# Shared expert's second product in four banks, and routing weights that travel with the rows

## What was changed

It has two parts. In the first, the shared expert's second product is computed for all 8 tiles over the first 128 inner units, and then for all over the last 48, into four PSUM banks with two tiles each; VectorE adds two tiles at a time. In the second, each token's normalized weight, times 0.5, is written behind its pair number as a 258th element of the row and is scattered with it. In the expert loop VectorE copies it out of the row (slot_w), and ScalarE applies it as the scale of its copy of the expert's result. The closing sum is then a plain add of four tiles at a time.

```diff
-        rows = sb("rows", [TT, 2, NT, D + 1])
+        rows = sb("rows", [TT, 2, NT, D + 2])
...
+        SHARED = (0, 5, 6, 7)
...
# SyncE, expert loop
-                    sp.wait_ge(pair_ready, e + 1)
+                    sp.wait_ge(pair_ready, 2 * e + 2)
...
# GpSimd, before the scatter
             pool.wait_ge(steps, 28)
+            pool.wait_ge(w_ready, 1)
...
# TensorE
             shared_part(1)
+            pe.wait_ge(steps, 22)
+            shared_out = lambda t: ps[SHARED[t // 2]][0:TT, t % 2 * D:(t % 2 + 1) * D]
+            for t in range(NT):
+                pe.matmul(shared_out(t), hs[0][:, t * TT:(t + 1) * TT], w2a[:, E, :], start=(t % 2 == 0), stop=False,
+                          skip_group_check=True)
             pe.wait_ge(sh_steps, 8)
             for t in range(NT):
-                if t >= 2:
-                    pe.wait_ge(sh_added, t - 1)
-                pe.matmul(ps[5 + t % 2][0:TT, 0:D], hs[0][:, t * TT:(t + 1) * TT], w2a[:, E, :], start=True, stop=False)
-                pe.matmul(ps[5 + t % 2][0:TT, 0:D], hs[1][0:FB, t * TT:(t + 1) * TT], w2b[:, E, :],
-                          start=False, stop=True).then_inc(sh_out, 1)
-            pe.wait_ge(sh_added, NT)
+                mm = pe.matmul(shared_out(t), hs[1][0:FB, t * TT:(t + 1) * TT], w2b[:, E, :], start=False, stop=True,
+                               skip_group_check=True)
+                if t % 2 == 1:
+                    mm.then_inc(sh_out, 1)
+            pe.wait_ge(sh_added, NT // 2)
...
# ScalarE, expert loop
+                    act.wait_ge(pair_ready, 2 * e + 2)
...
-                    act.activation(ye[1 - i][:, :], bY[1 - i][:, 0:D], ACT.Copy, scale=0.5).then_inc(y_ready, 1)
+                    act.activation(ye[1 - i][:, :], bY[1 - i][:, 0:D], ACT.Copy,
+                                   scale=slot_w[:, e:e + 1] ...).then_inc(y_ready, 1)
...
# VectorE, end of the router
-            dve.tensor_tensor(a3(w), a3(w), den[:, :].unsqueeze(1).broadcast_to([TT, 2, NT]), ALU.mult).then_inc(side, 1)
+            dve.scalar_tensor_tensor(out=rows[:, :, :, D + 1], in0=a3(w), scalar=0.5,
+                                     in1=den[:, :].unsqueeze(1).broadcast_to([TT, 2, NT]), op0=ALU.mult,
+                                     op1=ALU.mult).then_inc(w_ready, 1)
...
-            for t in range(NT):
-                dve.wait_ge(sh_out, t + 1)
-                dve.scalar_tensor_tensor(out=g.x[:, t, :], in0=ps[5 + t % 2][0:TT, 0:D], scalar=0.5, in1=g.x[:, t, :],
-                                         op0=ALU.mult, op1=ALU.add).then_inc(sh_added, 1)
+            for m in range(NT // 2):
+                dve.wait_ge(sh_out, m + 1)
+                xs = g.x[:, 2 * m:2 * m + 2, :]
+                dve.scalar_tensor_tensor(out=xs, in0=ps[SHARED[m]][0:TT, :].rearrange("p (a n) -> p a n", a=2), scalar=0.5,
+                                         in1=xs, op0=ALU.mult, op1=ALU.add).then_inc(sh_added, 1)
...
# VectorE, expert loop, after the copy of the pair number
+                    dve.tensor_copy(slot_w[:, n:n + 1] ..., xe[i][:, D + 1:D + 2]).then_inc(pair_ready, 1)
...
# VectorE, closing sum
-            for t in range(NT):
+            for n in range(2):
+                tiles = slice(4 * n, 4 * n + 4)
+                dve.wait_ge(gathered[n], 32)
                 for k in range(2):
-                    dve.wait_ge(gathered[t // 4], 32)
-                    if t or k:
-                        dve.wait_ge(summed, 2 * t + k)
-                    dve.scalar_tensor_tensor(out=g.x[:, t, :], in0=yg[:, k, t, :], scalar=w[:, k, t:t + 1],
-                                             in1=g.x[:, t, :], op0=ALU.mult, op1=ALU.add).then_inc(summed, 1)
+                    if k:
+                        dve.wait_ge(summed, 2 * n + 1)
+                    dve.tensor_tensor(g.x[:, tiles, :], g.x[:, tiles, :], yg[:, k, tiles, :], ALU.add).then_inc(summed, 1)
```

More of the change, by code:

```diff
@@ L2028, in phase_moe @@
         ps_, valid, base, sidx = [sb(n, [TT, 2, NT]) for n in ("pcol", "valid", "base", "sidx")]
-        su, slot_pair = sb("su", [TT, 2 * NT], U32), sb("slot_pair", [P, E], U32)
-        rows = sb("rows", [TT, 2, NT, D + 1])
+        su, slot_pair, slot_w = sb("su", [TT, 2 * NT], U32), sb("slot_pair", [P, E], U32), sb("slot_w", [P, E])
+        rows = sb("rows", [TT, 2, NT, D + 2])
         FB = FF - P
@@ L2033, in phase_moe @@
         w2a, w2b = sb("w2a", [P, E + 1, D]), sb("w2b", [FB, E + 1, D])
-        xe = [sb(f"xe{i}", [P, D + 1]) for i in range(2)]
+        xe = [sb(f"xe{i}", [P, D + 2]) for i in range(2)]
         xeT, ye = [[sb(f"{n}{i}", [P, 2 * P]) for i in range(2)] for n in ("xeT", "ye")]
@@ L2044, in phase_moe @@
         shared_in = N("shared_in")
-        rows_ready, scattered, pair_ready = N("rows_ready"), N("scattered"), N("pair_ready")
+        rows_ready, scattered, pair_ready, w_ready = N("rows_ready"), N("scattered"), N("pair_ready"), N("w_ready")
         gathered = [N("gathered0"), N("gathered1")]
@@ L2113, in _ @@
             for e in range(E):
-                pool.wait_ge(pair_ready, e + 1)
+                pool.wait_ge(pair_ready, 2 * e + 2)
                 pool.wait_ge(y_ready, e + 1)
@@ L2243, in step @@
                     act.wait_ge(y_psum, e + 1)
+                    act.wait_ge(pair_ready, 2 * e + 2)
                     if from_(n, 5):
                         act.wait_ge(y_stored[1 - i], 16 * (pair - 2 + i))
-                    act.activation(ye[1 - i][:, :], bY[1 - i][:, 0:D], ACT.Copy, scale=0.5).then_inc(y_ready, 1)
+                    act.activation(ye[1 - i][:, :], bY[1 - i][:, 0:D], ACT.Copy,
+                                   scale=slot_w[:, e:e + 1] if isinstance(e, int) else slot_w[:, bass.ds(e, 1)]).then_inc(y_ready, 1)
             s = stages(step)
@@ L2354, in step @@
                                     xe[i][:, D:D + 1]).then_inc(pair_ready, 1)
+                    dve.tensor_copy(slot_w[:, n:n + 1] if isinstance(n, int) else slot_w[:, bass.ds(n, 1)],
+                                    xe[i][:, D + 1:D + 2]).then_inc(pair_ready, 1)
                     dve.wait_ge(xT_psum, n + 1)
@@ L2650, in build @@
         g.vdram = nc.dram_tensor("vdram", [B, P, NK * H * (HD0 + 1)], F32).ap()
-        g.xbuf = nc.dram_tensor("xbuf", [E * CAP + 2 * T, D + 1], F32).ap()
+        g.xbuf = nc.dram_tensor("xbuf", [E * CAP + 2 * T, D + 2], F32).ap()
         g.ypairs = nc.dram_tensor("ypairs", [2 * T + E * CAP, D], F32).ap()
@@ L2747, in laid_out @@
     a["pair"] = (np.arange(2)[None, :, None] * T + token).astype(np.float32)
-    a["empty"] = np.zeros((E * CAP, D + 1), np.float32)
+    a["empty"] = np.zeros((E * CAP, D + 2), np.float32)
     a["empty"][:, D] = 2 * T + np.arange(E * CAP)
```

## What the kernel has to compute

```python
scores = jnp.sqrt(jax.nn.softplus(xt @ gate_w.T))
_, idx = jax.lax.top_k(scores + gate_b, K)                 # K = 2
w = jnp.take_along_axis(scores, idx, axis=1)
w = w / jnp.sum(w, axis=1, keepdims=True)
pos = ...                                                  # place of the pair in its expert's buffer
valid = pos < CAP                                          # CAP = 128
buf = jnp.zeros((E, CAP, D)).at[e, posc].add(x_pairs)      # E = 16, D = 256
h = silu(buf @ W1) * (buf @ W3)                            # 176 inner units, for each expert
out = jnp.einsum('ecd,edi->...', h, W2)
y_pairs = out[e, posc] * (w.reshape(-1) * valid)[:, None]
y = y_pairs.reshape(T, K, D).sum(axis=1)
shared = (silu(xt @ Ws1.T) * (xt @ Ws3.T)) @ Ws2.T
return y + shared
```

## The kernel as it stood

| what | before |
|---|---|
| time, median of 3 | 2256.84 us (2252.16 to 2257.62) |
| the profiled execution's own time | 2255.91 us |
| its span | 2254.1 us |
| TensorE busy, share of the span | 2012.9 us, 89% |
| VectorE busy | 1737.9 us, 77% |
| GpSimd busy | 1257.6 us, 56% |
| ScalarE busy | 1231.0 us, 55% |
| mixture of experts, from its first instruction to the last add to x | 1268.5 to 1389.7 |

### Its profile

How to read it: one execution, slowest core, us unless ns; L and a number is a source line. 1 busy time by engine, 2 the same in 40 slices (tenths; PEclk the granted TensorE clock), 3 DMA queues, 4 the chain that set the end, 5 groups by cost and what they waited for, 6 DMA issues and landing times. The chain is left out here.

```text
span 2254.1 us, 49181 instructions
## 1 busy us (share of the span) xinstructions
PE 2012.9 (89%) x17952; PEld 1659.3 (74%) x17952; DVE 1737.9 (77%) x2564; ACT 1231.0 (55%) x2130; POOL 1257.6 (56%) x1031
## 2 busy tenths in 40 slices
PE   6999999999999667999988794968999999999775
PEld 3888788878878555777777543657999999999763
DVE  5788888888888567888885434858999999999576
ACT  2788888888888514565654212754444444444432
POOL 0666666666666305454441131545989898988430
PEclk9999999999999866999999776989999999999888
DMA  2524323332422312434340433593222223221400
GB/s 89 172 99 166 127 98 129 134 127 98 154 115 110 152 48 98 172 136 163 133 165 33 167 98 97 146 242 116 88 109 87 109 87 109 93 110 39 173 21 17
DMA packets 115792, 260.35 MB, mean 115 GB/s; under 512 B 48002, under 2 KB 85283, under 8 KB 106515
## 3 DMA queue, kind: packets, MB, share of 16 engines
q1 hardware_dynamic: 111810, 247.05, 31.3%
q10 hardware_dynamic: 2304, 7.34, 0.8%
q0 software_dynamic: 1536, 3.94, 0.5%
HBM read 153.97 MB, written 108.28 MB: 116 GB/s over the span
## 5 line engine op out<-in xcount | busy, mean ns | idle before, releaser
L383 DVE TENSOR_REDUCE rk<-n_sq 128x1024 f32 (+2 forms) x384 | 465.7, 1213 | 124.5 <-ACT n_sq L331 122.3
L331 ACT ACTIVATE n_sq<-n_slot 128x1024 f32<-128x1024 f32 (+1 forms) x384 | 394.2, 1027 | 136.0 <-PE n_slot L291 126.6
L289 PE MATMUL n_slot<-n_wh,n_yh 128*128 128x512 f32 (+1 forms) x768 | 318.7, 415 | 2.0 <-PEq L482 2.0
L291 PE MATMUL n_slot<-n_wh,n_yl 128*128 128x512 f32 (+1 forms) x768 | 303.5, 395 | 0.0
L290 PE MATMUL n_slot<-n_wl,n_yh 128*128 128x512 f32 (+1 forms) x768 | 302.0, 393 | 0.0
L1438 POOL TENSOR_TENSOR p_S<-p_S,a_mb 128x896 f32<-128x896 f32 x94 | 255.3, 2752 | 67.7 <-ACT a_mb L1483 67.7
L1810 DVE TENSOR_REDUCE a_mpart<-a_pre 112x1 f32<-112x512 f32 (+1 forms) x384 | 238.7, 668 | 44.8 <-PE a_pre L1641 41.9
L1438 POOL TENSOR_TENSOR a_S<-a_S,a_mb 128x896 f32<-128x896 f32 (+1 forms) x89 | 240.7, 2740 | 39.5 <-ACT a_mb L1483 39.5
L1744 ACT ACTIVATE a_pr<-a_sc 128x896 f32<-128x896 f32 x192 | 171.8, 917 | 148.9 <-PE a_sc L1670 148.9
L263 POOL TENSOR_TENSOR n_khat<-n_kb,n_rs 128x240 f32<-128x240 f32 x192 | 114.3, 595 | 235.4 <-DVE n_rs L398 235.3
L1496 ACT ACTIVATE p_S<-p_S 128x896 f32<-128x896 f32 x96 | 91.5, 953 | 161.3 <-POOL p_S L1438 158.1
(11 more groups left out here) (395 smaller groups left out, 4758.3 us busy)
## 6 DMA issues: line engine op xcount, KB each, us to landing
vdram<-n_v SPq DMA_DIRECT2D x16, 1632.0 KB, 5.3
a_v<-vdram SPq DMA_DIRECT2D x16, 1632.0 KB, 6.8
kTdram<-n_kT SPq DMA_DIRECT2D x16, 1484.0 KB, 5.0
a_kT<-kTdram SPq DMA_DIRECT2D x16, 1484.0 KB, 7.6
n_yT<-in_ctxT SPq DMA_DIRECT2D x16, 750.0 KB, 9.1
yhdram<-n_yh SPq DMA_DIRECT2D x16, 750.0 KB, 6.4
yldram<-n_yl SPq DMA_DIRECT2D x16, 750.0 KB, 8.5
a_yh<-yhdram SPq DMA_DIRECT2D x16, 750.0 KB, 4.2
```

Of the source, the lines that this page charges most:

```text
L289: pe.matmul(dst, high, wh[:, cols], start=True, stop=False)
L291: mm = pe.matmul(dst, low, wh[:, cols], start=False, stop=True)
L331: act.activation(sq[0:n, w, :], slot[w][0:n, :], ACT.Square).then_inc(slot_free, 1)
L383: dve.tensor_reduce(g.rk[0:n, b, j, 8 * s:8 * s + 8], sq[0:n, (2 * j + s) % 3, :].rearrange("p (h d) -> p h d", h=8), X, ALU.add)\
```

## On the chip

About level: a run takes 0.42% less time than it did.

| | before | after |
|---|---|---|
| time, median | 2254.87 us (7 runs, 2251.20 to 2259.97) | 2245.52 us (7 runs, 2243.64 to 2248.47) |
| ratio | | 0.9958, interval 0.9947 to 0.9968 |
| profiled execution, its span | 2255.91, 2254.1 us | 2245.52, 2243.7 us |
| mixture of experts, first instruction to last add | 121.15 us | 111.09 us |
| the rest of the span | 2132.95 us | 2132.61 us |

The kernel is 0.42% faster, 9.35 us by the medians, and the profiled stage (the mixture of experts) is 10.1 us shorter. The stage starts 4.1 us earlier in the trace of after and what follows it takes 3.7 us longer. Neither belongs to the change: in ten profiled executions (these two and those of the experiments) the rest of the span took 2129 to 2139 us, whatever was changed.

What follows compares the result with a forecast made beforehand. Where the change acts, TensorE's queue was taken to set the pace. From 2256.8 us, 7.7 (shared product) and 4.5 (closing sum) came off, with 0 for the expert loop: 2244.6, rounded to 2244.5 us, range 2240 to 2250.

Steps and rivals of the forecast that it cites:

- The first transposes wait for the rows, not for the product: Ahead of the expert loop: scatter and load become the limit; net -7.7 us, with a scatter about 0.4 us later.
- The product runs at the full clock because the gap ahead of it is filled: Shared expert's second product: its first eight matmuls fill TensorE's 3.1 us gap, the clock stays up, last add near 1310.
- fallback case: Shared expert's second product: clock low throughout, end near 1318, only 3 us gained from the first part, time 2249 us.
- A piece of the product: Shared expert's second product: each of its 32 pieces takes about 0.28 us, so they end near 1309.
- The expert loop costs nothing more: Expert loop: a tiny copy added on VectorE falls in time it spends waiting for TensorE; 0 us.
- The closing sum: End of the stage: four adds of 1,024 columns take about 4.8 us in place of 9.32; net -4.5 us.
- The sum: Whole kernel: 2256.8 - 7.7 - 4.5 = 2244.6 us, rounded to 2244.5.
- The way to slower: Expert loop: new idle stretch leaves TensorE at 1.2 GHz through much of it, time near 2270 us; slower given 0.03.

## Review

### Why the prediction was right, and where its steps were off

The main cause: TensorE had been in the shared expert's second product, at 1.2 GHz, for 8 us after the first experts' rows had landed. Before, the first transposes started 10.6 us after the issue of their load; after, 2.1 us, which is the load itself. The new product alone, without the routing weights, made the stage 9.5 us shorter (121.15 to 111.62 us), 8.2 of it ahead of the first transposes, and the kernel faster at a ratio of 0.9970 (0.9959 to 0.9981). The routing weights alone, with the old product, made the stage 2.8 us shorter; of the whole time (0.9999, 0.9989 to 1.0010) no gain can be shown.

- **The first transposes wait for the rows, not for the product: right.** Forecast was 7.7 us less, net of a 0.4 us later scatter. Measured from the stage's start, they come 7.95 us sooner, with 0.44 us of delay in it.
- **The product runs at the full clock because the gap ahead of it is filled: it did, but filling the gap was only one of two ways to that gain.** Before, TensorE idled for 3.1 us, then ran at a granted clock of 0.50 for all 18 us of the product. With the idle stretch put back into the kernel after, and the matmuls over 128 and over 48 partitions still kept apart, the clock fell (0.58 in the first 2.8 us), came back inside the product, and the transposes started as early after the scatter (23.6 us; ratio 0.9964). With the old order by turns and only the gap filled with eight useless matmuls, it stayed at 1.00 and some 0.8 us was lost to the product (0.9968). With both faults, but in four banks, the transposes came 8.5 us late again. It takes the idle stretch and the order by turns together; why the two together hold the clock down stays open. The prediction's fallback case, a product at the low clock to its end near 1318, is what those two faults make, and the new order alone avoids it.
- **A piece of the product: forecast near 0.28 us, measured 0.23.** (A piece is half a matmul.) 0.28 is half of the old piece of 0.56 us, the clock's part. The order by turns also leaves TensorE without a weight load for 0.34 us at each change from 128 to 48 partitions or back, at the full clock. Nothing hangs on it, as the product was off the path by then. The Trainium skill (TensorE: Matmul & The Clock Gate, "Step-by-step: what each phase is for") says that weight loads are pulled ahead of running matmuls where the row groups don't conflict or the background buffer is the target. The runs of one kind agree: their 16 loads, 0.17 us each, run while TensorE's matmuls are busy throughout. With 128 and 48 rows by turns the trace shows no load ahead across the change.
- **The expert loop costs nothing more: wrong.** From first transpose to last row store it took 51.57 us for 50.39, so 1.2 us came back. The forecast looked only at the extra copy on VectorE, and in steady state every expert does still take 2.83 us. Two things weren't in the sum. One is the scale per row: with it ScalarE's copy takes 0.47 us for 0.38 and starts later behind its product. At the same full clock the loop took 49.35 us with the weights' part and 48.90 without it, 0.45 us more, which shows at the first stores and at the last ones. The other is the low clock at the loop's start. With twelve extra matmuls in the idle stretch of 6.3 us ahead of the loop, the first experts ran at 1.00 and the loop took 2.2 us less. But the kernel before had the low clock there too: its loop started at 0.50 for 5.2 us, that of after for 6.5, and the remaining 0.7 us are this difference. It isn't shown to belong to the change: with the new product alone the idle stretch was 6.2 us and the clock was back after 3.2 us, and with a third buffer for the last result, a change behind the loop's start, 5.7 and 3.9 us.
- **The closing sum: right mechanism, over-sized.** Forecast 4.8 us, measured 5.80. The four adds take 4.97 us, near the forecast; the missing term is 0.82 us of wait for the second half of the read back, which the slow old sum had covered. The gain is 3.5 us for 4.5. This is the term that was mis-sized.
- **The sum.** Forecast 12.2 us less (7.7 and 4.5), measured 9.35 by the medians and 10.1 in the stage. The loop (1.2) and the closing sum (1.0) make up the 2.1 us between 12.2 and 10.1. That the forecast time of 2244.5 us came within 1.0 us of the measured 2245.52 is partly luck: the kernel before, run again, was 2.0 us below the time that the forecast started from.
- **The way to slower (a low clock through much of the loop, 2270 us) didn't come about:** the clock did start at 0.50, but was back after 6.5 us, and then the loop ran at 2.83 us an expert as before. No row gave the 2270.

### What to carry to other kernels

When an engine works while landed data waits for it, ask at which clock and at which rate it works: here a product off the critical path in principle sat on it because it ran at half clock. Putting work into the wait ahead of it, or only grouping its matmuls by shape, each brought some 8 us alone, and the two together no more. A stage that gets shorter uncovers what it hid, so price the next waits too: here the landing of the read back (0.8 us), the wait for a free buffer before the loop's last store (1.4 us) and a start at the low clock (up to 2.2 us). In a kernel whose runs lie up to 0.4% apart, compare the stage, cut at the same events, beside the total.

### What the runs showed of the hardware that was not expected

- A busy TensorE doesn't always get its clock back. After 3.1 us without work, matmuls over 128 and 48 partitions by turns (0.56 us a piece) kept it busy in the trace for 18 us at a granted 0.50. The same matmuls in two runs of one kind (0.43 us a piece at first) were back at 1.00 before they ended, after about 4 us. The Trainium skill (TensorE: Matmul & The Clock Gate, "What you observe") tells of a transition to the faster rate during sustained matmul activity; the second case agrees and the first doesn't. The times bear the granted clock out: a matmul by turns took 1.12 us at 0.50 and 0.61 at 1.00.
- The order by turns doesn't lower a clock that is up: with the gap filled it ran at 1.00 to its end, at 0.61 us a matmul for 0.46 in runs of one kind.
- Eight extra matmuls with no use, in the gap of the kernel before, made the kernel faster by 0.32%. Twelve more in the idle stretch of the kernel after made the loop 2.2 us shorter in the trace; a gain of the whole time isn't shown (0.9944, 0.9926 to 0.9962, against 0.9958).
- After much the same idle stretch (5.7 to 6.3 us) and in the same loop, the clock stayed at 0.50 for 3.2, 3.9 and 6.5 us in three executions. One trace therefore doesn't price a start at the low clock.
- A copy of 128 x 256 from PSUM on ScalarE takes 0.47 us with a scale per row, 0.38 with a constant.
